# Feed-forward stage: normalising in four groups inside the steps, bias rows and GpSimd adds at other places

**Profile.** One profiled execution on the slowest core, in us unless ns is written; L12 is line 12 of the kernel. 1 busy time (PEld: TensorE's weight loads), 2 busy tenths in 40 slices (PEclk: granted clock), 3 DMA queues, 4 the chain that ended last, 5 costly groups with the idle time before them and its releaser, 6 DMA issues. The chain is left out here.

```text
span 1141.6 us, 32239 instructions
## 1 busy us (share of the span) xinstructions
PE 1046.7 (92%) x11660; PEld 891.0 (78%) x11660; DVE 877.1 (77%) x2283; ACT 675.3 (59%) x1550; POOL 584.0 (51%) x712
## 2 busy tenths in 40 slices
PE   5799999999999999957999999999999999996797
PEld 4588888888888888846888888887988888884364
DVE  5666677777667776767889898898989899876775
ACT  5555555555555666645747666674747656561386
POOL 4966666666666777744443634444353535350400
PEclk9799999999999999977999999999999999998599
DMA  7111111111221222020000000000000000001001
GB/s 233 56 39 41 45 38 38 37 37 37 78 78 65 66 65 65 1 75 0 3 1 0 0 0 0 0 0 0 0 0 0 0 0 0 1 2 43 5 29 42
DMA packets 33248, 34.83 MB, mean 31 GB/s; under 512 B 14313, under 2 KB 22953, under 8 KB 32946
## 3 DMA queue, kind: packets, MB, share of 16 engines
q1 hardware_dynamic: 33202, 34.23, 10.1%
HBM read 31.07 MB, written 3.15 MB: 30 GB/s over the span
## 5 line engine op out<-in xcount | busy, mean ns | idle before, releaser
L1374 DVE SCALAR_TENSOR_TENSOR xc<-m_pC,conv_w,xc 128x248 f32<-128x248 f32 (+2 forms) x576 | 223.7, 458 | 13.1 <-ACT xc L1172 12.2
L684 ACT ACTIVATE prob<-a_pS,nmax 128x257 f32<-128x257 f32 x256 | 119.3, 472 | 177.0 <-DVE nmax L731 159.4
L1172 ACT ACTIVATE xc<-m_pC,conv_b,conv_w 128x256 f32<-128x256 f32 x192 | 97.9, 562 | 117.2 <-PE m_pC L1508 117.2
L1508 PE MATMUL m_pC<-m_xrTs,w_high 128*128 128x256 f32 x768 | 149.8, 298 | 18.6 <-DVE xc L1374 16.5
L1508 PEld LDWEIGHTS m_pC<-m_xrTs,w_high 128*128 128x128 f32 x768 | 114.8, 193 | 31.3 <-DVE xc L1374 21.7
L65 POOL TENSOR_TENSOR kT<-kT_in,kT 128x257 fp32r<-128x257 f32 x128 | 88.5, 692 | 70.3 <-ACT kT L672 70.0
L1128 POOL TENSOR_TENSOR sz<-xc,sz 128x512 f32<-128x512 f32 x64 | 84.0, 1313 | 76.1 <-DVE xc L1397 76.0
L731 DVE TENSOR_REDUCE nmax<-a_pS 128x2 f32<-128x514 f32 x128 | 88.7, 693 | 39.1 <-PE a_pS L891 37.9
L65 POOL TENSOR_TENSOR ctxT<-ctxT_in,ctxT 128x512 fp32r<-128x512 f32 x64 | 75.9, 1186 | 74.5 <-DVE ctxT L60 74.5
L865 PE MATMUL a_pX<-ctxT,wk 128*128 128x258 f32 x768 | 109.3, 292 | 0.0
L875 PE MATMUL a_pX<-wv,ctxT 128*128 128x256 f32 x768 | 107.2, 289 | 0.0
(11 more groups left out here) (234 smaller groups left out, 2329.9 us busy)
## 6 DMA issues: line engine op xcount, KB each, us to landing
ctx_rows<-in_ctx SPq DMA_DIRECT2D x64, 256.0 KB, 2.6
w_stage<-in_in_w SPq DMA_DIRECT2D x8, 388.0 KB, 3.2
x_all<-in_x SPq DMA_DIRECT2D x4, 512.0 KB, 7.1
w<-in_w SPq DMA_DIRECT2D x2, 1024.0 KB, 10.0
w_out<-in_out_w SPq DMA_DIRECT2D x4, 512.0 KB, 3.8
sz<-in_in_w SPq DMA_DIRECT2D x2, 1024.0 KB, 6.0
out<-f_y SPq DMA_DIRECT2D x16, 128.0 KB, 1.7
w1T_dram<-w1T SPq DMA_DIRECT2D x1, 512.0 KB, 2.6
```

The costliest lines, as they stand in the source:

```text
L684: act.activation(prob[:, i, g, 0:S], pS[:, half, 0:S], ACT.Exp, bias=nmax[:, i, c, half:half + 1], accum_out=rsum[:, i, g:g + 1]).then_inc ...
L1172: act.activation(conv_out(j), pC[s % 2][:, i * W2:(i + 1) * W2], ACT.Identity, bias=conv_b[:, j:j + 1], scale=conv_w[:, j, TAPS - 1:TAPS]) ...
L1374: ins = stt(out, new, conv_w[:, j, TAPS - 1 - k:TAPS - k], out, ALU.mult, ALU.add)
L1508: ins = pe.matmul(pC[s % 2][:, i * W2:(i + 1) * W2], w[:, c, col:col + P].bitcast(F32R), xrTs[:, xp, c, :].bitcast(F32R), start=(n == 0 an ...
```

**Old kernel.**

| | before |
|---|---|
| median of the runs | 1142.23 us |
| profiled execution, its own time | 1143.39 us |
| profiled span | 1141.6 us |
| TensorE matmul busy | 1046.7 us (92%) |
| VectorE busy | 877.1 us (77%) |
| ScalarE busy | 675.3 us (59%) |
| GpSimd busy | 584.0 us (51%) |
| mean granted TensorE clock | 0.966 |
| feed-forward stage, from its first instruction | 1044.5 to 1141.6 us |

**Task.**

```python
def bitlinear(x, W, b):      # ternary weights, 8-bit activations per row
    w_scale = clip(mean(abs(W)), EPS, None)
    Wq = clip(round(W / w_scale), -1, 1) * w_scale
    x_scale = clip(max(abs(x), axis=-1), EPS, None)
    xq = clip(round(x * (127 / x_scale)), -128, 127) * (x_scale / 127)
    return einsum('bnd,hd->bnh', xq, Wq) + b

def ffn(x, W1, b1, W2, b2):  # 2048 rows, 256 -> 1024 -> 256
    return bitlinear(gelu(bitlinear(x, W1, b1)), W2, b2)

x = x + ffn(layernorm(x), W1, b1, W2, b2)
```

**Change tried.** Rows are normalised and scaled in four groups of four tiles: group 0 ahead of the steps as before, groups 1, 2 and 3 at the end of VectorE's steps 0, 4 and 8. VectorE's bias rows of groups 0 to 3 are written at the end of steps -3, 1, 5 and 9. TensorE transposes them in steps -2, 2, 6 and 10, behind the step's first matmul and ahead of its second; ScalarE copies them at the end of those steps. GpSimd adds the second bias to a tile as soon as that tile's first quantisation is done.

```diff
-        NB = NT - NA
-        GROUPS = ((0, NA), (NA, NT))
...
             def _(pool):
                 pool.wait_ge(in_b2, 16)
-                pool.wait_ge(xk1_ok, 2)
                 for t in range(NT):
+                    pool.wait_ge(q1_ok, t + 1)
                     pool.tensor_tensor(xb[:, t, :], sh.x[:, t, :], b2[:, :], ALU.add).then_inc(pool_ok, 1)
...                                                   # scalar, end of step
-                    if t == -2:
-                        rows(0)
-                    if 1 <= t <= NB // 4:
-                        rows(t)
+                    if exists(t + 2) and t % NA == 2:
+                        rows((t + 2) // NA)
...                                                   # vector, scales and bias_rows
-                    lo, hi = GROUPS[n]
+                    lo, hi = n * NA, (n + 1) * NA
...                                                   # vector, step
-                    if t == -3:
-                        bias_rows(0)
+                    if exists(t + 3) and t % NA == 1:
+                        bias_rows((t + 3) // NA)
                     if exists(t - 4):
...
-                    if t == -1:
-                        scales(1)
-                        bias_rows(1)
+                    if exists(t) and exists(t + NA) and t % NA == 0:
+                        scales(t // NA + 1)
...                                                   # tensor
-                    pe.wait_ge(c9_ok, 2 if n == 0 else 4)
+                    pe.wait_ge(c9_ok, 2 * n + 2)
...
                         ins.then_inc(h_ps, 1)
+                    if exists(t + 2) and t % NA == 2:
+                        rows((t + 2) // NA)
                     if exists(t - 3):
...
                         ins.then_inc(q1T_ps, 1)
-                    if t == -2:
-                        rows(0)
-                    if 1 <= t <= NB // 4:
-                        rows(t)
```

**Effect.** New time over old: 0.9942, so faster.

The kernel after takes 1135.47 us (median of 5 runs, 1134.83 to 1137.13) against 1142.16 us before (5 runs, 1141.65 to 1143.2): 6.7 us less, ratio 0.9942, 95% interval 0.9931 to 0.9954. The profiled execution of after took 1136.72 us, its span is 1135.0 us. The feed-forward stage begins at 1044.54 us in its trace and at 1044.49 us in that of before, so nearly all of the difference lies in the stage: 90.5 us against 97.1 us.

The account below looks back on a forecast made before the run. The prediction held the filled feed-forward stage to be bound by TensorE, after a slow fill. It summed 9 us gained less some 3.3 given back to 5.7 us, hence 1136.5 us, 8 times in 10 between 1132 and 1141.

Parts of the forecast that it names:

- 9 us gained in the fill: Slow fill before the stage's steady part: the sum's gain, from an estimated 7 to 11 us earlier start.
- 3.3 us given back: Four-tile blocks at steps 4 and 8 plus bias rows, transposes and copies: some 3.3 us lost in all.
- these rounds: Fill: three rounds where ScalarE's bias-row copy waits for transposes, next matmuls 1.72 us late; removing them saves some 2.1 us each.
- the transposes done when ScalarE comes to the copy: Bias-row transposes, issued behind the first matmuls, should be finished when ScalarE reaches its copy.
- 7 to 11 us earlier: Fill: the seventh tile's first matmuls start this much earlier; the spread is how long TensorE stays at half clock.
- VectorE's block for twelve tiles: End of step -1: normalising, maxima and small operations, about 9.5 us, leave the fill; they delay the tile TensorE awaits.
- The stops at steps 4 and 8: Four-tile blocks of about 3.3 us delay the second quantisation; each stalls TensorE about 2.8 us, step 4's perhaps partly hidden.
- the slack: VectorE's slack in a step is only 0.55 us, so each later four-tile block stalls TensorE.
- the prediction's way to the other side: Two stalls halve TensorE's clock for a step or two each, giving back over 5 us more, ending at 1143 us.
- a relief: GpSimd's adds, beside which quantising ops took 0.82 instead of 0.35 us, now come one by one; no separate gain given.

**Why the prediction was right in its sum, and which steps missed.**

The forecast was 1136.5 us (1132 to 1141), the kernel took 1135.47 us. The sum was near, but two of its terms were undersized in opposite directions (9 us gained in the fill, where 11.3 came; 3.3 us given back, where 4.7 came), so that it came so near is partly luck.

**Main cause of the gain.** It is the place of TensorE's transposes of the bias rows. At the end of TensorE's step they made ScalarE wait, then copy, before the GELU that frees the accumulator, and TensorE's next first matmuls started 1.72 us late, three times. Behind the step's first matmul TensorE has other work while ScalarE copies and does the GELU. With the transposes alone moved, in the kernel before, the whole took 1136.56 us, 6.2 less than before; with everything else changed and the transposes left at the end of the step it took 1141.31 us, no measurable gain. The prediction gave these rounds "some 2.1 us each", 6.3 in all. That is near the 6.2 us, but made up otherwise: in the trace with the transposes alone moved the stage is 7.6 us shorter, 4.0 of it waits of TensorE that are gone and 3.6 TensorE's work done faster, as it comes to full clock sooner. The prediction also had the transposes done when ScalarE comes to the copy. That was so in one round of three: ScalarE's idle time ended with them in step 2 (2.40 us of it) and in step 10 (0.57 us), not in step 6. In step 2 TensorE had 2.3 us of other transposes to do meanwhile, and lost nothing.

**The fill.** The prediction had the seventh tile's first matmuls 7 to 11 us earlier, 9 in its sum; they were 11.3 us earlier. It named VectorE's block for twelve tiles, about 9.5 us long, first. The block is the smaller part. Counted from the stage's first instruction, the seventh tile's first matmuls come after 46.5 us in the kernel before, 38.9 us with the transposes alone moved, and 35.1 us in the kernel after: 7.6 us for the transposes' place and 3.8 us for the rest of the change.

**The stops at steps 4 and 8.** The prediction had each of the two blocks of four tiles, worth 3.3 us of VectorE, stop TensorE by about 2.8 us, the first perhaps partly hidden. Two such stops are 5.6 us without the bias rows, so the 3.3 us in its sum do not follow from its own terms; it holds little more than one. The step that failed is the slack. The 0.55 us that were taken for it are VectorE's idle time ahead of the second quantisation. What counts is how long before TensorE's transposes of a tile that quantisation ends, and that is 3.2 us in the steady part of the kernel before. So the block at step 4 stopped TensorE for nothing: the second quantisation, 0.98 us long, ended at 1082.06 us and TensorE came to it at 1082.25 us. It used the margin up, though, which had grown back to only 1.4 us at step 8. The block there stopped TensorE for 1.65 us.

**The clock.** That the stops drop TensorE's clock was the prediction's way to the other side, not a term of its sum. It happened once, after step 8: from the eleventh to the thirteenth tile's first matmuls 11.12 us went by instead of 7.35, 3.8 us for a stop of 1.65, as TensorE's work took 9.17 instead of 7.35 us, four transposes of bias rows (0.4 us) included. With 0.9 us lost between the seventh and the ninth tile, 4.7 us were given back (37.73 against 33.02 us from the seventh tile on) where the sum had 3.3. Two stops at full clock were forecast; one stop with a fall of the clock came.

**What the prediction left out.** It counted GpSimd's adds tile by tile as a relief. They came right behind each first quantisation, and as soon as VectorE was late its second quantisation ran beside them: 873 ns in the mean instead of 703. With the adds in one run, as before, the kernel took 1132.51 us, 3.0 less, and the stop was 0.51 us. The Trainium skill ("SBUF — State Buffer", section "Who interferes with whom") says that a `tensor_scalar` of VectorE in a two-port mode and GpSimd block each other on a shared pair of ports, and that `tensor_reduce` does not take part. By that rule the trace agrees: beside an add the quantisation took 0.97 to 0.99 us instead of 0.69 (0.77 us, twice, beside GpSimd's single run in the kernel before), and the row maxima next to GpSimd's run in the kernel before kept their 1.21 us.

**What regrouping is worth.** With the transposes moved and the adds in one run, the four groups spread over the steps, instead of two, are the only difference between 1136.56 and 1132.51 us, and between stages of 89.5 and 88.0 us. So regrouping pays 1.5 to 4 us by itself. With the adds spread over the steps as well, in the kernel after, next to nothing of that is left (1135.47 us, stage 90.5 us).

**The two give-backs are one.** With the block of the last four tiles at step 2, where VectorE had been idle for 2.25 us, the kernel took 1132.1 us. Its stop was gone, with the adds in one run it was short, and in both TensorE stayed at full clock to the end. So their 3.4 and 3.0 us overlap and are not to be added. The two together were not run.

What stays open is the exact worth of regrouping with the transposes at the end of the step: the runs of that kernel spread over 1139.39 to 1148.14 us, and its one trace shows a stage 2.3 us shorter than before while the medians show no difference. Open too is whether the clock falls in every run of the kernel after: its trace is of a run of 1136.72 us with a mean granted clock of 0.968, while three of its five runs had 0.970 or 0.971.

**What to carry to other kernels.**

In a software pipeline, put a small producer (here four transposes of 0.5 us together) behind the work that its consumer's engine has to wait for anyway, not at the end of the step where the next step's chain runs through it; that alone was worth 6 us. An engine's slack is not its idle time in a step but the margin by which its result is ready before the next engine takes it (3.2 us here, where the idle time was 0.55); a block that fits the margin stops nothing, but the next one finds only what has grown back. So put extra blocks in the fill while the engine still idles. Before spreading GpSimd's work over the steps, look which VectorE operation it will run beside, once VectorE is the late one.

**What the runs showed of the hardware.**

In the kernel after, the granted clock falls after the stop, when the work is already back. Its trace in stretches of 2 us, with TensorE's busy time and its granted clock (1.00 is 2.4 GHz, 0.50 is 1.2 GHz):

```profile
1096.00:1098.00 2.00, 2.00 (x12) 1.00 0.00 0
1098.00:1100.00 2.00, 0.35 (x4) 1.00 0.00 0
1100.00:1102.00 2.00, 2.00 (x11) 0.51 0.20 65
1102.00:1104.00 2.00, 1.70 (x5) 0.63 0.03 9
1104.00:1106.00 2.00, 2.00 (x20) 1.00 0.19 66
```

This stop of 1.65 us was followed by some 3 us at half clock. The length of a stop alone does not decide it. In the kernel with all else as after but the transposes at the end of the step, two stops of 1.72 us at full clock, ended at 1091.83 and 1109.12 us, were followed by none; the first of them:

```profile
1090.00:1092.00 2.00, 0.28 (x4) 1.00 0.00 0
1092.00:1094.00 2.00, 2.00 (x11) 1.00 0.19 66
1094.00:1096.00 2.00, 2.00 (x18) 1.00 0.00 0
```

Nor were the stops of 1.1 us between the last tiles, and one of 0.51 us in the kernel with the adds in one run. What made the difference these traces do not show. The fill of before has such a fall too: it is at half clock up to the stop that ends at 1078.19 us, the clock rises during that stop, is full when the work is back, then falls, and half clock comes back twice up to about 1090 us.

```profile
1076.00:1078.00 2.00, 0.47 (x4) 0.78 0.00 0
1078.00:1080.00 2.00, 1.81 (x7) 1.00 0.00 0
1080.00:1082.00 2.00, 2.00 (x12) 0.57 0.00 0
...
1088.00:1090.00 2.00, 2.00 (x11) 0.50 0.04 12
```

The Trainium skill ("TensorE: Matmul & The Clock Gate", Part 1) says that the gate that follows TensorE's activity knows only half and full rate; by that rule the trace agrees, since values in between stand only in stretches that hold a change of level, and in stretches without one the clock is 0.50 or 1.00.

Small operations feel GpSimd too. In the fill of after a `tensor_tensor` on 128 x 12 elements took 0.67 us beside the first add (0.18 us before). TensorE's transposes waited for it, and the first tile's weight load came 1053.28 - 1044.54 = 8.7 us after the stage's first instruction, against 1051.29 - 1043.04 = 8.3 us with the adds in one run.

```profile
1051.14 0.72 POOL L1783 TENSOR_TENSOR f_xb<-x_all,f_b 128x256 f32<-128x256 f32 x1 [22.47 <-DVE f_q L1883]
1051.23 0.67 DVE L1866 TENSOR_TENSOR f_c<-f_rest,f_c 128x12 bf16<-128x12 f32 x1
```
